# A cross-attention and expert kernel: PE's middle batches written out, the experts' halves cut by ScalarE and VectorE piece by piece

## The chip, the cores and the metric

The kernel runs on one core of a Trainium2 chip. Times are device microseconds of one execution. TensorE is PE, VectorE is DVE, ScalarE is ACT, GpSimd is POOL and SyncE is SP. Each engine has its own instruction queue, works in that order, and meets the others only at semaphores. DMAs are issued from SP, POOL and ScalarE.

## The reference, cut to what matters

Four batches of 512 rows (x) attend to four contexts of 1024 rows; then each row goes through the best two of eight experts.

```python
q = feature_map(layernorm(x) @ Wq.T); gate = sigmoid(layernorm(x) @ Wg.T + bg)
k, v = split(ctx @ Wkv.T); k = feature_map(k)        # where(t > 0, t + 1, exp(t)), 16 heads of 32
attn = (q @ (k.T @ v)) / (q . sum(k) + 1e-6)         # per head
x = x + (attn * gate) @ Wo.T
w, sel = top_k(layernorm(x) @ Wr, 2); w = softmax(w)
x = x + sum over e of gate_e * (layernorm(x) @ We[e] + be[e])
```

All of it is in 32-bit floats, with widths of 512 and expert weights `We` of 8 x 512 x 512.

## The kernel before, in words

PE multiplies numbers that are split in two halves: a high half (a copy into a type that PE takes at a higher rate) and a low half (the number less its high half). Each product is three matmuls per 128 of the inner size: high by high, high by low, low by high (`three`, lines 1092 to 1100). So each operand is cut once: ScalarE copies the high half, DVE subtracts for the low half (`high` and `low`, L637 and L805). A projection of 128 rows is 12 matmuls.

The batches run in order. `keys(b, before_)` goes through the 8 context tiles of batch b: PE turns the tile (step T), multiplies for keys and values (step P), and adds to the key-value summary (step KV). Between these stand steps of the batch before: its second norm's rows are turned (T of kind z), the router's logits are made (L), and a prefix count gives each row its place (K). Towards the end the next x tiles are turned (T of kind x). `queries(b)` goes through query projections (Q), gates (G), attention (A, L1184), output projection (O). The lists KEYS and QUERIES set this order, and PE, ScalarE and DVE all follow the same list. PE runs keys(0), then a loop of three passes over queries(b) and keys(b + 1) (L1205), then queries(3), written out. ScalarE, DVE, POOL and SP have loops of three passes at the same place.

ScalarE, at a P step of values in `keys`, copies v (L678), and may then write rows of a norm (`norm_x`, `norm_x2`, L647). DVE, at that place, takes statistics of x in tiles 2 and 3, and goes on to `pick_two` (L, ending in L845) and `rank_two` (K, L851 to L858), whose last result is called slot.

POOL computes the powers for both norms (`scale`, L499), sends each tile's normalized rows to the experts' lists in DRAM (`scatter`, two indirect DMAs, L492), and prepares the experts' weights. Expert 0 is cut into PE's resident weights R. Experts 1 to 7 can't go there yet, as R still holds the attention's weights; each is loaded in halves to `e_raw`, cut into `aux` by a copy of 128 x 1024 (L530) and a subtract (L532), and stored in DRAM (L536). Expert 1 is cut ahead of the loop, experts 2 and 3 in the first pass, and so on, in four `cut_to_dram` per pass, three ahead of and between the scales and scatters and one at the end. When all 14 stores are in (wx_stored), SP loads the halves of experts 1, 2, 3 and on into R (L374), writes pads into the lists, and loads the first expert tiles.

Then the expert tiles run: per tile of 128 rows PE turns it (L1164) and multiplies it by its expert's halves; the results go to DRAM, are gathered per row and added to x.

Of the kernel before, what the change touches and what calls it, by code (L numbers as in the profile page):

```python
# [5 lines left out]
F32 = mybir.dt.float32  # L6
# [4 lines left out]
ALU = mybir.AluOpType  # L11
# [3 lines left out]
P = 128  # L15
# [5 lines left out]
def xattn_moe_kernel(nc, x, ctx_in, wq_t, wg_t, bg, wkv_t, wo_t, wr, we, be, out):  # L21
# [36 lines left out]
    with ExitStack() as stack:  # L58
# [3 lines left out]
        def sem(name):  # L62
            return stack.enter_context(nc.semaphore(name))
# [123 lines left out]
        e_loaded = [sem(f"e_loaded{i}") for i in range(2)]  # L187
        wx_loaded = [sem(f"wx_loaded{e}") for e in range(1, E)]
        wx_low, wx_stored = sem("wx_low"), sem("wx_stored")
        consts, zeroed = sem("consts"), sem("zeroed")  # L190
        w_high, w_low = sem("w_high"), sem("w_low")
        e_high, we_ready = sem("e_high"), sem("we_ready")
# [109 lines left out]
        def res_tile(c):  # L302

            return x2r[:, bass.ds(c, 1), :].rearrange("p a d -> p (a d)")

        block = stack.enter_context(nc.Block())


        @block.sync
        def _(sp):  # L310
# [63 lines left out]
                sp.dma_start(R[:, 2 * e:2 * e + 2, :, :].rearrange("p a k d -> p (a k d)").bitcast(F32), wx_dram[e, :, :]).then_inc(wx_loaded[e - 1], 16)  # L374

            PAIRS = (FIRST[1] - 3) // 2
            sp.wait_ge(wx_stored, 16 * 2 * (E - 1))
            sp.wait_ge(SEMS["v"], nth("v", B - 1, ST - 1))
            load_halves(1)
            load_halves(2)  # L380
# [54 lines left out]
        def _(pool):  # L435
# [51 lines left out]
            def scatter(g, b, t):  # L487

                pool.wait_ge(SEMS["slot"], nth("slot", b, t))
                passed()  # L490
                for j in range(2):
                    nc.gpsimd.indirect_dma_start(out=xs_dram[g][:, :], out_offset=bass.IndirectOffsetOnAxis(ap=xidx[:, t, j:j + 1], axis=0),  # L492
                                                 in_=xn[t], in_offset=None).then_inc(scattered[t], 16)
# [11 lines left out]
                pool.dma_start(e_raw[:, 2 * h:2 * h + 2, :],  # L505
                               we[e, h * 2 * P:(h + 1) * 2 * P, :].rearrange("(k p) f -> p k f", p=P)).then_inc(e_loaded[h], 16)

            def load_expert_at(e, h):

                pool.dma_start(e_raw[:, 2 * h:2 * h + 2, :],  # L510
                               we[bass.ds(e, 1), h * 2 * P:(h + 1) * 2 * P, :].rearrange("a (k p) f -> p (a k) f", p=P)).then_inc(e_loaded[h], 16)

            def cut_first(h):

# [8 lines left out]
            def cut_to_dram(e, h):  # L523

                ks = slice(2 * h, 2 * h + 2)
                u = 2 * e - 2 + h
                pool.wait_ge(e_loaded[h], 16 * e + 16)
                pool.wait_ge(wx_stored, 16 * u)
                passed()
                nc.gpsimd.tensor_copy(aux[:, 0:2, :], e_raw[:, ks, :]).then_inc(e_high, 1)  # L530
                pool.wait_ge(e_high, 2 * e + h + 1)
                nc.gpsimd.tensor_tensor(aux[:, 2:4, :], e_raw[:, ks, :], aux[:, 0:2, :].bitcast(F32),  # L532
                                        ALU.subtract).then_inc(wx_low, 1)
                pool.wait_ge(wx_low, u + 1)
                passed()
                pool.dma_start(wx_dram[bass.ds(e, 1), :, :].rearrange("x p (a k d) -> p (x a) k d", a=2, k=KT)[:, :, ks, :],  # L536
                               aux[:, :, :].rearrange("p (a k) d -> p a k d", a=2).bitcast(F32)).then_inc(wx_stored, 16)
# [8 lines left out]
            load_expert(1, 1)  # L546
            cut_to_dram(1, 0)
            cut_to_dram(1, 1)
            start, per = n_step[0], TT + 1
            with pool.Fori(0, B - 1) as b:  # L550
                n_step[1:] = [per, b]
                load_expert_at(2 * b + 2, 0)
                load_expert_at(2 * b + 2, 1)
                cut_to_dram(2 * b + 2, 0)
                load_expert_at(2 * b + 3, 0)
                cut_to_dram(2 * b + 2, 1)
                load_expert_at(2 * b + 3, 1)
                for t in range(TT):
                    scale(1, t, 1, "_x2", b, t)
                cut_to_dram(2 * b + 3, 0)  # L560
                scatter(0, b, 0)
                scatter(0, b, 1)
                scale(0, 0, TT, "_x", b + 1, 0)
                scatter(0, b, 2)
                scatter(0, b, 3)
                cut_to_dram(2 * b + 3, 1)
                assert n_step[0] == start + per
            n_step[:] = [start + per * (B - 1), 0, 0]

            last = B - 1  # L570
# [47 lines left out]
        def _(act):  # L618
# [37 lines left out]
            def norm_x2(b, t):  # L656
                act.wait_ge(SEMS["scale_x2"], nth("scale_x2", b, t))
                if t >= 2:
                    act.wait_ge(SEMS["t_a"], nth("t_a", b, t))
                norm(1, t, "x2n", b, x2[:, t, :])  # L660

            def keys(b, before_):
                for step, kind, i in KEYS:
                    if before_ is None and (step, i) in CHUNKS and kind in ("", "z"):
                        high_w(CHUNKS[step, i])
                    elif step == "T":
                        high(kind, b if kind != "z" else before_, i)
                    elif step == "P" and kind == "k":
                        act.wait_ge(SEMS["k"], nth("k", b, i))
                        act.wait_ge(SEMS["kv"], nth("kv", b, i - 2))  # L670
                        nc.scalar.activation(khat[:, i % 2, :], pj_bank("expk", i)[:, :], ACT.Relu)  # L671

                        act.wait_ge(SEMS["khat"], nth("khat", b, i - 2)) if i >= 2 else act.wait_ge(SEMS["qhat"], nth("qhat", b, i - 2))
                        nc.scalar.activation(expk[:, i % 2, :], pj_bank("expk", i)[:, :], ACT.Exp).then_inc(SEMS["expk"], 1)  # L674
                    elif step == "P":
                        act.wait_ge(SEMS["v"], nth("v", b, i))
                        act.wait_ge(SEMS["kv"], nth("kv", b, i - 2))
                        nc.scalar.copy(vones[:, i % 2, :, 0:HD], pj_bank("v_copied", i)[:, :].rearrange("p (g c) -> p g c", g=HEADS)).then_inc(SEMS["v_copied"], 1)  # L678
                        if i == 0 and before_ is not None:
                            norm_x2(before_, TT - 1)  # L680
                        if i in (4, 5):
                            norm_x(b, i - 4, before_)
                        if i == 6:
                            norm_x(b, 2, before_)
                            norm_x(b, 3, before_)
                    elif step == "L":
                        exp_gap(before_, i)
# [22 lines left out]
            def high_m(m, slot):  # L710
                act.wait_ge(MOE["t_m"], mth(m))
                if m is FIRST_TILE:
                    act.wait_ge(wx_stored, 16 * 2 * (E - 1))
                act.wait_ge(MOE["m_done"], mth(m - 2))
                nc.scalar.copy(xsT_hi[:, slot, :, :], tp[slot][:, :, :]).then_inc(MOE["h_m"], 1)  # L715

# [58 lines left out]
        def _(dve):  # L775
# [85 lines left out]
            def keys(b, before_):  # L861
                for step, kind, i in KEYS:
                    if before_ is None and (step, i) in CHUNKS and kind in ("", "z"):
                        low_w(CHUNKS[step, i])
                    elif step == "T" and kind != "z":
                        low(kind, b, i)
                    elif step == "P" and kind == "k":
                        dve.wait_ge(SEMS["expk"], nth("expk", b, i))

                        nc.vector.scalar_tensor_tensor(khat[:, i % 2, :], expk[:, i % 2, :], 1.0, khat[:, i % 2, :],  # L870
                                                       ALU.min, ALU.add).then_inc(SEMS["khat"], 1)
                    elif step == "P":
                        if i in (2, 3):
                            stats_x(b, 2 * i - 4)
                            stats_x(b, 2 * i - 3)
                    elif step == "L":
                        pick_two(before_, i, pj_bank("logit_copied", i))
                    elif step == "K":
                        rank_two(0, before_, i, pj_bank("ranked", i))
                dve.wait_ge(SEMS["kv"], nth("kv", b, ST - 1))  # L880
                for a, n, c0 in ((0, HD, 0), (HD, 1, P)):
                    own = mask[:, c0:c0 + HG * n].rearrange("p (a c e) -> p a c e", a=1, e=n).broadcast_to((P, G, HG, n))
                    each_head = kvp[:, :, a:a + n].rearrange("p g (c e) -> p g c e", c=1).broadcast_to((P, G, HG, n))
                    last = nc.vector.tensor_tensor(kvbd[:, :, c0:c0 + HG * n].rearrange("p g (c e) -> p g c e", e=n), each_head, own, ALU.mult)
                last.then_inc(SEMS["kvbd"], 1)
# [181 lines left out]
        def _(pe):  # L1067
# [134 lines left out]
            turn("c", 0, 0, ctx_raw[:, 0, 0, :])  # L1202
            keys(0, None)
            pe.wait_ge(w_low, 5 * KT)
            with pe.Fori(0, B - 1) as b:  # L1205
                queries(b)
                keys(b + 1, b)
            queries(B - 1)
# [76 lines left out]
```

## Time and profile before

| | before |
|---|---|
| median of three timed runs | 627.38 us (624.67 to 627.81) |
| profiled execution | 625.68 us, its span 624.1 us, mean granted clock 0.958 |
| PE matmul busy | 552.2 us, 88% |
| DVE, ScalarE, POOL busy | 51%, 32%, 27% |
| keys(0) | up to about 64 us |
| the loop's three passes | about 64 to 381 us |
| queries(3), then the expert tiles | from 381 us on |

A share of busy time is an average over stages. Where PE is busy its pace still depends on the granted clock, given as a share of full speed; where it is idle, the profile names the instruction that released it, or "issue" when no other engine did. Since matmuls are pipelined, a matmul's duration is longer than the distance to the next.

### The profile page before, as it was taken

What the parts mean: (1) busy time and instruction counts of PE and PEld (TensorE: products, weight loads), DVE (VectorE), ACT (ScalarE), POOL (GpSimd) and SP (SyncE); (2) the same over time, 40 slices, a digit from 0 to 9 for tenths busy, and PEclk for the clock granted to TensorE, in tenths of its full rate; (3) what the DMA queues carried; (4) which work ended last, traced back from release to release, by engine and by line L of the source; (5) the groups of instructions that cost most, each with busy time, mean ns of one, the idle gap of its engine ahead of it and who ended that gap; (6) DMA issues with size and microseconds to landing.
All of it is one profiled execution on the core that took longest, in us unless ns stands there. A gap on an engine that the chain in (4) does not pass through costs nothing.

```text
span 624.1 us, 12946 instructions
## 1 busy us (share of the span) xinstructions
PE 552.2 (88%) x4192; PEld 447.5 (72%) x4193; DVE 321.2 (51%) x857; ACT 198.3 (32%) x348; POOL 166.7 (27%) x193
## 2 busy tenths in 40 slices
PE   6999997999789999969999999994999999979750
PEld 4777786778668877858887787883677888757540
DVE  4553384365316637522764644772566444427653
ACT  5455322434423353433244353432111111101100
POOL 3015644314550121554030250010112000064414
PEclk9999998999979999998999999997999999997995
DMA  8703253612541051355024127769856568688956
GB/s 266 290 36 135 102 199 139 237 68 104 204 146 58 31 206 68 133 175 200 3 82 189 51 86 308 265 229 422 334 194 209 166 208 276 197 262 267 403 189 185
DMA packets 44450, 114.25 MB, mean 183 GB/s; under 512 B 4976, under 2 KB 4976, under 8 KB 43504
## 3 DMA queue, kind: packets, MB, share of 16 engines
q1 hardware_dynamic: 24240, 57.43, 26.7%
q0 software_dynamic: 11232, 39.85, 17.9%
q10 hardware_dynamic: 8928, 16.26, 6.9%
q8 instruction: 36, 0.59, 0.4%
q14 instruction: 14, 0.11, 0.1%
HBM read 66.86 MB, written 46.66 MB: 182 GB/s over the span
## 4 chain that ended last, share of the span: by engine, by line
PE 67%; issue 7%; DMA 7%; POOL 3%; DVE 2%; ACT 1%; another core or an unknown queue 1%; POOLq 0%; DVEq 0%; ACTq 0%; SPq 0%
PE pj L1097 19%; PE pj L1099 18%; PE pj L1098 18%; PE tp L1089 4%; DMA khat<-xs 4%; PE tp L1164 3%; PE pj L1184 2%; PE kvb L1156 1%; POOL aux L532 1%; DMA wraw<-in_L_ffn_We_dram 1%; DMA we_halves<-aux 1%; PE pj L1106 1%; DVE R L805 1%; DMA num<-y,gidx 1%
## 5 line engine op out<-in xcount | busy, mean ns | idle before, releaser
L1097 PE MATMUL pj<-R 128*128 128x512 f32 x448 | 187.1, 418 | 23.2 <-issue 11.9
L1099 PE MATMUL pj<-R 128*128 128x512 f32 x448 | 178.6, 399 | 0.0
L1098 PE MATMUL pj<-R 128*128 128x512 f32 x448 | 178.4, 398 | 0.0
L1097 PEld LDWEIGHTS pj<-R 128*128 128x128 f32 x448 | 86.2, 192 | 41.2 <-issue 12.9
L1099 PEld LDWEIGHTS pj<-R 128*128 128x128 f32 x448 | 86.1, 192 | 19.8
L1098 PEld LDWEIGHTS pj<-R 128*128 128x128 f32 x448 | 86.6, 193 | 15.7
L1097 PE MATMUL pj<-R,aux 128*128 x184 | 78.2, 425 | 9.3 <-DVE aux L809 4.6
L1099 PE MATMUL pj<-R,aux 128*128 x184 | 73.5, 399 | 0.0
L1098 PE MATMUL pj<-R,aux 128*128 x184 | 73.5, 399 | 0.0
L715 ACT CAST aux<-tp 128x512 fp32r<-128x512 f32 x46 | 26.9, 585 | 125.7 <-PE tp L1164 104.9
L870 DVE SCALAR_TENSOR_TENSOR khat<-buf,khat 128x512 f32<-128x512 f32 x32 | 27.6, 863 | 58.7 <-ACT buf L674 52.4
L805 DVE TENSOR_TENSOR R<-tp,R 128x512 fp32r<-128x512 f32 x64 | 43.8, 685 | 25.4 <-ACT R L637 25.4
L499 POOL TENSOR_TENSOR rstd<-rstd,mhalf 128x1 f32<-128x1 f32 (+1 forms) x20 | 13.4, 668 | 139.5 <-DVE rstd L823 139.4
L1097 PEld LDWEIGHTS pj<-R,aux 128*128 128x128 f32 x184 | 35.7, 194 | 18.6 <-issue 12.6
L492 POOL DMA_INDIRECT xs<-normed,xidx x16 | 15.9, 991 | 104.9 <-DVE xidx L858 102.4
L597 POOL DMA_INDIRECT qhat<-y,gidx x16 | 15.2, 950 | 100.0 <-issue 77.8
L809 DVE TENSOR_TENSOR aux<-tp,aux 128x512 fp32r<-128x512 f32 x46 | 31.7, 689 | 18.8 <-ACT aux L715 15.2
L1099 PEld LDWEIGHTS pj<-R,aux 128*128 128x128 f32 x184 | 35.7, 194 | 7.7
L1098 PEld LDWEIGHTS pj<-R,aux 128*128 128x128 f32 x184 | 35.8, 195 | 6.1
L637 ACT CAST R<-tp 128x512 fp32r<-128x512 f32 x64 | 37.7, 589 | 6.7 <-PE tp L1089 6.3
L1164 PE MATMUL tp<-ident,khat 128*128 128x128 f32 x184 | 28.6, 279 | 11.3 <-DMA khat<-xs 9.4
L671 ACT ACTIVATE khat<-pj 128x512 f32<-128x512 f32 x32 | 19.1, 598 | 57.8 <-PE pj L1099 57.8
(160 smaller groups left out, 681.6 us busy)
## 6 DMA issues: line engine op xcount, KB each, us to landing
we_halves<-aux POOLq DMA_DIRECT2D x14, 1024.0 KB, 5.0
R<-we_halves SPq DMA_DIRECT2D x7, 2048.0 KB, 11.4
khat<-xs SPq DMA_DIRECT2D x46, 256.0 KB
wraw<-in_L_ffn_We_dram POOLq DMA_DIRECT2D x16, 512.0 KB, 6.4
buf<-in_ctx_dram SPq DMA_DIRECT2D x15, 512.0 KB, 3.5
y<-kvbd ACTq DMA_DIRECT2D x23, 256.0 KB
y<-zeros ACTq DMA_DIRECT2D x23, 256.0 KB
wraw<-in_x_dram SPq DMA_DIRECT2D x4, 1024.0 KB, 7.7
```

The source lines that it names most:

```text
L492: nc.gpsimd.indirect_dma_start(out=xs_dram[g][:, :], out_offset=bass.IndirectOffsetOnAxis(ap=xidx[:, t, j:j + 1], axis=0), in_=xn[t], in_o ...
L637: nc.scalar.copy(dst, src).then_inc(SEMS["h_" + kind], 1)
L671: nc.scalar.activation(khat[:, i % 2, :], pj_bank("expk", i)[:, :], ACT.Relu)
L715: nc.scalar.copy(xsT_hi[:, slot, :, :], tp[slot][:, :, :]).then_inc(MOE["h_m"], 1)
L805: nc.vector.tensor_tensor(lo, tp_bank("l_" + kind, i)[:, :, :], hi.bitcast(F32), ALU.subtract).then_inc(SEMS["l_" + kind], 1)
L809: nc.vector.tensor_tensor(xsT_lo[:, slot, :, :], tp[slot][:, :, :], xsT_hi[:, slot, :, :].bitcast(F32), ALU.subtract).then_inc(MOE["l_m"], 1)
L870: nc.vector.scalar_tensor_tensor(khat[:, i % 2, :], expk[:, i % 2, :], 1.0, khat[:, i % 2, :], ALU.min, ALU.add).then_inc(SEMS["khat"], 1)
L1089: last = nc.tensor.transpose(bank[:, k, :], src[:, k * P:(k + 1) * P], ident[:, :])
L1097: nc.tensor.matmul(bank[:, :], s_hi(k), m_hi(k), start=(k == 0), stop=False)
L1098: nc.tensor.matmul(bank[:, :], s_hi(k), m_lo(k), start=False, stop=False)
L1099: last = nc.tensor.matmul(bank[:, :], s_lo(k), m_hi(k), start=False, stop=(k == KT - 1))
L1164: last = nc.tensor.transpose(tp[slot][:, k, :], xs_raw[:, slot, k * P:(k + 1) * P], ident[:, :])
```

## The change

Four things are done. PE's loop of three passes is written out, so that its code for queries(0) to keys(3) stands three times in a row. POOL no longer cuts experts 2 to 7: each is loaded in four pieces of 128 x 512 to `e_raw`, ScalarE copies a piece's high half to `aux` at each context tile's v step, and DVE subtracts the low half at the same step, so eight pieces (two experts) per batch. POOL loads the pieces, stores each one's two halves, and tells by `piece_free` when a half of `aux` may be written again: piece i + 1 is freed in `store_piece(i)`, when the store of piece i - 1 has landed. SP's and ScalarE's waits for wx_stored become waits for the two stores of expert 1 and for the pieces' stores. The loops of the other engines stay.

```diff
+        def staged(i, half):
+            return aux[:, 2 * (i % 2) + half, :]
...
-            sp.wait_ge(wx_stored, 16 * 2 * (E - 1))
+            sp.wait_ge(wx_stored, 32)
+            for s in range(2):
+                sp.wait_ge(piece_stored[s], 16 * KT * (B - 1))
             sp.wait_ge(SEMS["v"], nth("v", B - 1, ST - 1))
...
+            def load_piece(e, k):
+                pool.dma_start(e_raw[:, k, :], we[bass.ds(e, 1), k * P:(k + 1) * P, :].rearrange("a p f -> p (a f)")).then_inc(piece_loaded[k], 16)
+            def store_piece(b, i):
+                if i >= 1:
+                    pool.wait_ge(piece_stored[(i - 1) % 2], b * 16 * KT + 16 * ((i + 1) // 2))
+                    pool.sem_inc(piece_free, 1)
+                pool.wait_ge(piece_low, b * ST + i + 1)
+                passed()
+                pool.dma_start(wx_dram[bass.ds(2 * b + 2 + i // KT, 1), :, :]
+                               .rearrange("x p (a k d) -> p (x a) k d", a=2, k=KT)[:, :, i % KT, :],
+                               aux[:, 2 * (i % 2):2 * (i % 2) + 2, :].bitcast(F32)).then_inc(piece_stored[i % 2], 16)
...
+            pool.wait_ge(wx_stored, 32)
+            pool.sem_inc(piece_free, 1)
             start, per = n_step[0], TT + 1
             with pool.Fori(0, B - 1) as b:
                 n_step[1:] = [per, b]
-                load_expert_at(2 * b + 2, 0)
-                load_expert_at(2 * b + 2, 1)
-                cut_to_dram(2 * b + 2, 0)
-                load_expert_at(2 * b + 3, 0)
-                cut_to_dram(2 * b + 2, 1)
-                load_expert_at(2 * b + 3, 1)
+                pool.sem_inc(piece_free, 1)
+                for k in range(KT):
+                    load_piece(2 * b + 2, k)
                 for t in range(TT):
                     scale(1, t, 1, "_x2", b, t)
-                cut_to_dram(2 * b + 3, 0)
-                scatter(0, b, 0)
-                scatter(0, b, 1)
-                scale(0, 0, TT, "_x", b + 1, 0)
-                scatter(0, b, 2)
-                scatter(0, b, 3)
-                cut_to_dram(2 * b + 3, 1)
+                for i in range(ST):
+                    if 2 <= i < 2 + TT:
+                        scatter(0, b, i - 2)
+                    if i == 3:
+                        scale(0, 0, TT, "_x", b + 1, 0)
+                    store_piece(b, i)
+                    if i < KT:
+                        load_piece(2 * b + 3, i)
+                pool.wait_ge(piece_stored[1], b * 16 * KT + 16 * KT)
...
                             norm_x2(before_, TT - 1)
+                        if before_ is not None:
+                            act.wait_ge(piece_loaded[i % KT], before_ * 32 + 16 * (i // KT + 1))
+                            act.wait_ge(piece_free, before_ * ST + i + 1)
+                            nc.scalar.copy(staged(i, 0), e_raw[:, i % KT, :]).then_inc(piece_high, 1)
                         if i in (4, 5):
                             norm_x(b, i - 4, before_)
...
                             stats_x(b, 2 * i - 3)
+                        if before_ is not None:
+                            dve.wait_ge(piece_high, before_ * ST + i + 1)
+                            nc.vector.tensor_tensor(staged(i, 1), e_raw[:, i % KT, :], staged(i, 0).bitcast(F32), ALU.subtract).then_inc(piece_low, 1)
                     elif step == "L":
...
-            with pe.Fori(0, B - 1) as b:
+            for b in range(B - 1):
                 queries(b)
                 keys(b + 1, b)
```

## Rows read from the trace of the kernel before

**Rows 1.** The page, part 4: shares of the chain that ended last, by engine.

```profile
PE 67%; issue 7%; DMA 7%; POOL 3%; DVE 2%; ACT 1%; another core or an unknown queue 1%; POOLq 0%; DVEq 0%; ACTq 0%; SPq 0%
```

**Rows 2.** Timeline of PE (start, us, what, idle before): first query projections, batches 1 to 3.

```profile
174.06 0.79 PE L1097 MATMUL pj<-R 128*128 128x512 f32 x1 [6.15 <-issue]
...
280.36 0.79 PE L1097 MATMUL pj<-R 128*128 128x512 f32 x1 [5.70 <-issue]
...
381.45 0.50 PE L1097 MATMUL pj<-R 128*128 128x512 f32 x1 [0.66 <-DVE R L805]
```

**Rows 3.** Windows (from:to, us, busy by engine, PEclk, DMA), query projections to attention.

```profile
63.83:77.56 13.73, 13.73 (x61) 11.21 (x61) 4.12 (x6) 5.63 (x9) 8.51 (x7) 1.00 0.31 115
174.06:190.15 16.09, 16.09 (x61) 13.07 (x62) 2.82 (x4) 5.63 (x9) 6.75 (x6) 0.84 0.55 195
280.36:296.20 15.84, 15.84 (x60) 12.94 (x61) 3.70 (x4) 5.63 (x9) 6.58 (x6) 0.86 0.55 193
381.45:395.18 13.73, 13.73 (x60) 11.37 (x61) 8.10 (x26) 5.63 (x9) 0.00 (x0) 1.00 0.80 316
```

**Rows 4.** Timeline of the loop's first pass: expert 1's last store, second norm, PE.

```profile
77.36 0.68 POOL L536 DMA_DIRECT2D we_halves<-aux  x1 [0.61 <-POOL aux L532]
...
91.84 0.14 DVE L823 TENSOR_SCALAR rstd<-mv 128x1 f32<-128x1 f32 x1
...
100.83 0.68 POOL L499 TENSOR_TENSOR rstd<-rstd,mhalf 128x1 f32<-128x1 f32 x1
...
103.88 0.72 PE L1097 MATMUL pj<-R 128*128 128x512 f32 x1 [3.77 <-DVE R L805]
```

**Rows 5.** Timeline of PE: key projections of context tile 1, batches 1 to 3.

```profile
116.33 0.50 PE L1097 MATMUL pj<-R 128*128 128x512 f32 x1 [1.42 <-DVE R L805]
...
223.19 0.50 PE L1097 MATMUL pj<-R 128*128 128x512 f32 x1 [1.44 <-DVE R L805]
...
329.24 0.50 PE L1097 MATMUL pj<-R 128*128 128x512 f32 x1 [1.44 <-DVE R L805]
```

**Rows 6.** Timelines of POOL and DVE ahead of the second of these.

```profile
219.60 2.38 POOL L532 TENSOR_TENSOR aux<-wraw,aux 128x1024 fp32r<-128x1024 f32 x1
...
220.66 1.87 DVE L870 SCALAR_TENSOR_TENSOR khat<-buf,khat 128x512 f32<-128x512 f32 x1 [3.26 <-ACT buf L674]
```

**Rows 7.** Lines L626 and L796 (duration ns min/median/max): attention's weights cut.

```profile
L626 ACT CAST R<-wraw x12: 603/618/622, 4.5 to 49.2; 128x512 fp32r<-128x512 f32 x12
...
L796 DVE TENSOR_TENSOR R<-wraw,R x12: 680/693/694, 5.1 to 49.9; 128x512 fp32r<-128x512 f32 x12
```

**Rows 8.** Window around the second row of rows 5.

```profile
216.00:228.00 12.00, 10.56 (x53) 8.53 (x52) 4.30 (x9) 6.36 (x11) 4.86 (x5) 1.00 0.87 307
```

**Rows 9.** Page, part 6 (us to landing), and the landings of tile xs.

```profile
buf<-in_ctx_dram SPq DMA_DIRECT2D x15, 512.0 KB, 3.5
...
DMA to landing us min/median/max: 2.0/3.4/7.1
```

**Rows 10.** Timelines of DVE, PE and POOL, batch 2's keys, tiles 2 to 4.

```profile
241.54 0.16 DVE L858 SCALAR_TENSOR_TENSOR xidx<-idf,rank_t 128x2 uint32<-128x2 f32 x1
...
245.54 0.17 DVE L829 COPY lg<-pj 128x8 f32<-128x8 f32 x1
...
249.10 0.16 DVE L858 SCALAR_TENSOR_TENSOR xidx<-idf,rank_t 128x2 uint32<-128x2 f32 x1
...
249.04 0.60 PE L1089 MATMUL tp<-ident,buf 128*128 128x128 f32 x4
...
256.15 0.60 PE L1089 MATMUL tp<-ident,buf 128*128 128x128 f32 x4
...
250.08 0.96 POOL L492 DMA_INDIRECT xs<-normed,xidx  x1 [5.14 <-DVE xidx L858]
...
252.33 1.05 POOL L499 TENSOR_TENSOR rstd<-rstd,mhalf 128x4 f32<-128x4 f32 x1
```

**Rows 11.** Timeline of SP's queue: the first loads of expert halves.

```profile
379.64 13.34 SPq L374 DMA_DIRECT2D R<-we_halves  x3
```

More of the change, by code:

```diff
@@ L189, in xattn_moe_kernel @@
         wx_low, wx_stored = sem("wx_low"), sem("wx_stored")
+        piece_loaded = [sem(f"piece_loaded{k}") for k in range(KT)]
+        piece_stored = [sem(f"piece_stored{s}") for s in range(2)]
+        piece_high, piece_low, piece_free = sem("piece_high"), sem("piece_low"), sem("piece_free")
         consts, zeroed = sem("consts"), sem("zeroed")
@@ L506, in load_expert @@
                                we[e, h * 2 * P:(h + 1) * 2 * P, :].rearrange("(k p) f -> p k f", p=P)).then_inc(e_loaded[h], 16)
-            def load_expert_at(e, h):
-                pool.dma_start(e_raw[:, 2 * h:2 * h + 2, :],
-                               we[bass.ds(e, 1), h * 2 * P:(h + 1) * 2 * P, :].rearrange("a (k p) f -> p (a k) f", p=P)).then_inc(e_loaded[h], 16)
+            def load_piece(e, k):
[9 more added lines that the diff above has]
+                               aux[:, 2 * (i % 2):2 * (i % 2) + 2, :].bitcast(F32)).then_inc(piece_stored[i % 2], 16)
             def cut_first(h):
@@ L712, in high_m @@
                 if m is FIRST_TILE:
-                    act.wait_ge(wx_stored, 16 * 2 * (E - 1))
+                    for s in range(2):
+                        act.wait_ge(piece_stored[s], 16 * KT * (B - 1))
                 act.wait_ge(MOE["m_done"], mth(m - 2))
```

## The prediction

> **What bounds the kernel now.** I read the chain of waits first. It is PE for two thirds of the span; "issue", time in which an engine waits for nothing that the profile shows, is 7%, and POOL 3% [rows 1]. So I looked for the places where PE itself stands still, with the timeline of PE over the four batches. In the middle of the kernel there are four kinds of loss.
>
> At two turns of PE's loop, from batch 1 to 2 and from 2 to 3, PE idles 6.15 and 5.70 us and the releaser is "issue". At the third boundary, where PE leaves the loop and runs on into code that stands once, the same instruction waits 0.66 us, for DVE [rows 2]. The reader is to see that the inputs were there in all three cases and only the jump back differs.
>
> After the two turns PE runs slowly. From the first query projection to the first attention matmul it needs 16.09 and 15.84 us, with granted clocks of 0.84 and 0.86, a mix of the two levels 1.2 and 2.4 GHz; behind the third boundary it needs 13.73 us at 1.00 [rows 3].
>
> In the first pass of the loop PE stands 3.77 us at 103.88 [rows 4]. The inputs of the second norm were ready for tile 0 at 91.84, but POOL's power (L499) for it runs at 100.83: POOL was cutting expert 2 and does its work in order. ScalarE waited for it, and ScalarE's next copy is the one PE needed.
>
> One smaller place is at tile 1 of each batch's keys: 1.42, 1.44 and 1.44 us for DVE's low half [rows 5]. DVE was late since its khat instruction took 1.87 us while POOL's subtract ran (219.60 to 221.98) [rows 6]; a DVE pass of that size over two SBUF inputs takes 0.69 alone (L796) [rows 7].
>
> **The change part by part.** The sum is made against the profiled execution, 625.68 us (span 624.1); the three timed runs have their median at 627.38, 0.3% above it.
>
> (a) PE's loop written out. The distance from tile 1's key projection to the next batch's first query projection is 174.06 - 116.33 = 57.73, 280.36 - 223.19 = 57.17, and without a turn 381.45 - 329.24 = 52.21 [rows 2, 5]. Two turns go: 5.52 + 4.96 = 10.5 us gained. What is late next is DVE's low half of the last x tile, as at 381.45.
>
> (b) The clock after the turns: (16.09 - 13.73) + (15.84 - 13.73) = 4.5 us gained [rows 3]. It needs the idle time that is left at the boundary to be short. An idle of 1.44 us left the granted clock at 1.00 in the stretch 216 to 228 [rows 5, 8]; the boundary will have about 1.2 (below).
>
> (c) POOL's cutting leaves the path of the second norm. In the first pass, A0 (the first attention matmul) to tile 1's key projection takes 116.33 - 77.56 = 38.77 us, in the second 223.19 - 190.15 = 33.04 [rows 3 to 5], where the stretches of rows 3 end at each A0. New in front of the first norm are a wait for expert 1's two stores and four piece loads: the last store is issued at 77.36, and even with 7.1 us, the longest landing of the transfers into xs, it is in at 84.5 [rows 4, 9]; four issues of 0.7 us, as that store's, make 87.3, before 91.84. Gained: 5.7 us, and the cover is 4.5 us thick.
>
> (d) khat of tile 0 no longer meets POOL's subtract: 1.87 - 0.69 = 1.2 us in each of three batches, of the 1.44 that PE waits there [rows 5 to 7]. Bounds 0 and 1.44 each; I take 1.2, so 3.5 us.
>
> (e) What is added on ScalarE and DVE. Each context tile of batches 1 to 3 gets one copy (0.62 us, as L626) and one subtract (0.69 us, as L796) [rows 7], 24 of each, 15 and 17 us in all. Both engines have idle time in every tile, so the length alone costs nothing but at the last tile, where copy and subtract stand ahead of the last x tile's halves: about 0.65 us per boundary. The order is what costs. ScalarE waits in its queue for piece_free, and behind it stand norm_x, the next relu, exp and high half. Piece i+1 is freed by POOL in store_piece(i), which for i = 2 to 5 stands behind scatter i-2, and for i = 3 behind the power for the next x as well. The scatter waits for DVE's slot, and DVE's pick_two and rank_two stand behind its own piece. That is a ring. One turn of it: slot to first scatter 250.08 - 249.26 = 0.82; two scatters 252.33 - 250.08 = 2.25; copy 0.62; subtract 0.69; pick_two and rank_two 249.26 - 245.54 = 3.72; about 8.1 us [rows 7, 10]. A tile of PE takes 256.15 - 249.04 = 7.11 us [rows 10]. The ring turns three times, for slots 1 to 3, with the power (1.05 us) and the short product behind it once; at slot 3 no pick_two is left.
>
> Followed on the second pass's clock, with (d) taken off (tile 1's key projection at 222.0): slot 0 at 241.1 (241.70 before [rows 10], less 1.2, plus a subtract of 0.6 to the next start); 0.82 + 2.25 later, with a semaphore, piece 3 is free at 244.2, wanted behind v's copy at 243.3. Copy, subtract and DVE's 3.72 make slot 1 at 249.25; scatters and power free piece 4 at 253.75, wanted at 251.75. The same again gives slot 2 at 258.8. Behind it come khat and DVE's low half of tile 6, to 260.1; PE is ready for that half at 259.15 (256.15 less 1.2, plus 4.2 for the v projection and the small steps) and waits 1.0 us. Piece 5 is free at 261.95, wanted at 258.9; copy, subtract and rank_two alone, a third of the 3.72, make slot 3 at 264.5, and piece 6 is free at 267.65. Then norm_x 3 waits for scatter 3's landing, issue 266.6 plus 3.4 us (the median of the transfers into xs, 2.0 to 7.1) [rows 9], so 270.0. Behind it ScalarE has seven instructions in a row until the last x tile's high half ends at 274.35; DVE's low half ends at 275.2, and PE's first query projection starts there, after 1.2 us of idle. That is 53.25 us after 222.0, against 52.21: 1.04 us lost per batch. The lower bound is 0 (landing at 2.0 and every wait hidden), the upper 1.04 + (7.1 - 3.4) = 4.7. Stores of pieces are in the queues beside that scatter, so I take 1.5 each, 4.5 us in three batches.
>
> [...]
>
> (f) The last piece is cut after the last batch's last tile. Its subtract ends at 274.5, about 0.7 before PE's first query projection; issue and landing of 512 KB, 0.8 + 3.5 us [rows 9], put the first load of expert halves at 3.6 us behind that projection. Before it was issued at 379.64, 1.8 us ahead of 381.45 [rows 2, 11]: 5.4 us later. It moves past nothing in SP's order; the third load waits for the query projections in any case, and the pads behind it for the planner. Bounds 0 and 5.4; I take 0.5, as SP's issues and not the bytes set when the pads end.
>
> Sum: -10.5 - 4.5 - 5.7 - 3.5 + 4.5 + 0.5 = -19.2, so 606.5 us.
>
> **The rivals.**
> The ring is dearer: scatter 3 lands late in every batch, 4.7 instead of 1.5 us. For it: 7.1 us occurs [rows 9], and stores run beside. Against: it needs the worst landing three times. 606.5 + 9.6 = 616.
>
> The written-out code waits too: if PE's "issue" time belongs to fetching code and not to the jump, (a) and (b) stay and the time is 621.5. Against: PE runs past 381.45 into new code with 0.66 us of wait [rows 2].
>
> [...]
>
> The expert halves delay the first expert tiles by all of 5.4 us: 611.5.
>
> Not faster: the ring again, from the point where a turn takes 10 us instead of 8.1. ScalarE, held at piece_free, then gives tile i+1's high half after PE wants it, in four tiles of each batch. Per turn 1.9 us more, times 12, is 23 us, and the time 629, slower. It would take scatters of about 2 us each instead of 0.96, or stores of 512 KB that take over 11 us to land (a piece waits for the store two before it, so the landing has nearly two tiles) against 3.5 [rows 9]. I see nothing for it but that three engines now wait for each other in order.
>
> **How the numbers follow.** The forecast has 0.60, with its own range of 602 to 611; dear ring 0.12; port 0.06; written-out code 0.08; late halves 0.05; not faster 0.09. The predicted time is the forecast's, 606.5. Low end: 4.3 for (d) and nothing for (e) and (f), 625.7 - 25.0 = 600.7, so 601. High end: the dear ring plus the 0.3% by which the timed median lies above the profiled run, 618. Above lie the written-out rival and most of the slower one, 0.16, and little below. Half a per cent, 3 us, is what a measurement tells from no change here. The rivals but the last are faster by more than that: 0.91; the last splits into 0.03 within it and 0.06 slower.
>
> **What would show it.** (a) PE's "issue" idle of 5 to 6 us gone at the two boundaries, with about 1.2 us for DVE in its place. (b) Granted clock 1.00 behind them, 13.7 us to A0. (c) No idle of 3.77 us in the first pass, and POOL's power within a microsecond or so of DVE's result. (d) khat of tile 0 at 0.69. (e) ScalarE idle before the copies of pieces 3 to 6, growing to piece 5, released by POOL; PE idle about 1 us at tile 6's key projection. (f) First halves issued 3 to 4 us behind the query projection, the first expert tile no later against it. It is wrong if tile 1 to query projection is much above 53.3, if (a)'s idle stays, or if the stretch from 381.45 on grows by more than 1 us.

## The result, and the profile after

The changed kernel takes 608.26 us (median of 10 runs, 604.44 to 612.68) against 626.2 before (10 runs): a ratio of 0.972, with an interval of 0.9685 to 0.9757. The profiled execution took 608.56 us, with a span of 607.0 against 624.1. It was predicted faster, at 606.5.

Here is the timeline of PE at the places of two of the four kinds of loss: the first query projections of batches 1 to 3, and the key projection of tile 1 in the second pass.

```profile
163.65 0.51 PE L1125 MATMUL pj<-R 128*128 128x512 f32 x1 [1.30 <-DVE R L830]
...
263.44 0.50 PE L1125 MATMUL pj<-R 128*128 128x512 f32 x1 [1.29 <-DVE R L830]
...
363.19 0.50 PE L1125 MATMUL pj<-R 128*128 128x512 f32 x1 [1.29 <-DVE R L830]
...
209.24 0.50 PE L1125 MATMUL pj<-R 128*128 128x512 f32 x1 [0.26 <-DVE R L830]
```

The 6.15 and 5.70 us of "issue" [rows 2] are gone; in their place stands a wait for DVE of 1.3 us, at all three boundaries alike. The wait at tile 1 fell from 1.44 [rows 5] to 0.26.

The windows from the query projections to the attention (span of time, busy by engine, PEclk, DMA):

```profile
163.65:177.39 13.74, 13.74 (x61) 11.38 (x62) 3.40 (x6) 5.63 (x9) 2.86 (x5) 1.00 0.32 114
263.44:277.20 13.76, 13.76 (x61) 11.39 (x62) 3.40 (x6) 5.63 (x9) 2.86 (x5) 1.00 0.32 114
363.19:376.92 13.73, 13.73 (x60) 11.37 (x61) 8.10 (x26) 5.63 (x9) 0.69 (x1) 1.00 0.79 307
```

All three now take what the last alone took [rows 3], at a granted clock of 1.00. In the first pass POOL loads four pieces and is there for the second norm 0.3 us after DVE's result; it was 9 us late [rows 4], and PE's stall of 3.77 us is gone. And tile 0's khat takes 0.69 us, since POOL computes nothing beside it [rows 6]:

```profile
83.23 2.38 POOL L519 DMA_DIRECT2D wraw<-in_L_ffn_We_dram  x4 [5.08 <-issue]
91.81 0.57 POOL L508 TENSOR_TENSOR rstd<-rstd,mhalf 128x1 f32<-128x1 f32 x1 [6.20 <-DVE rstd L848]
...
207.90 0.69 DVE L895 SCALAR_TENSOR_TENSOR khat<-buf,khat 128x512 f32<-128x512 f32 x1 [3.25 <-ACT buf L694]
```

From here on a pass is the stretch between the first attention matmuls (A0) of two batches. The three passes took 112.6, 106.1 and 99.0 us before and take these now; the fourth row is the rest of the kernel, 228.9 before:

```profile
77.50:177.38 99.88, 96.72 (x865) 79.30 (x865) 56.30 (x172) 44.11 (x78) 25.85 (x39) 1.00 0.41 148
177.38:277.18 99.80, 96.63 (x866) 79.17 (x864) 56.22 (x172) 44.00 (x78) 23.00 (x34) 1.00 0.36 127
277.18:376.93 99.75, 96.64 (x866) 79.16 (x865) 60.91 (x192) 43.99 (x78) 20.79 (x30) 1.00 0.39 143
376.93:607.00 230.07, 186.61 (x1045) 150.38 (x1043) 121.18 (x288) 38.36 (x67) 44.38 (x49) 0.92 0.75 258
```

Two passes got shorter, by 12.7 and 6.3 us. The third, which had no turn and no stall to lose, got longer by 0.8 us although it too won 1.2 us at tile 1. So about 2 us per pass came in, and that is the part worth finding. Two places hold most of it: 0.64 us more at the boundary (1.30 for 0.66), and the summary step in tile 3, where PE halts and the profile names "issue" and no other engine:

```profile
230.67 0.23 PE L1184 MATMUL kvb<-buf,khat 128*32 128x33 f32 x2 [0.20 <-issue]
231.41 0.27 PE L1184 MATMUL kvb<-buf,khat 128*32 128x33 f32 x4 [0.50 <-issue]
232.16 0.51 PE L1184 MATMUL kvb<-buf,khat 128*32 128x33 f32 x26 [0.48 <-issue]
```

Before there was one such halt, of 0.48 us. PE's turning step for tile 5 now follows that for tile 4 after 9.17 us instead of 8.45.

The ring of waits that the prediction priced is almost absent. ScalarE's copies of pieces 3 and 4 (L704):

```profile
230.58 0.62 ACT L704 CAST aux<-wraw 128x512 fp32r<-128x512 f32 x1
...
240.72 0.62 ACT L704 CAST aux<-wraw 128x512 fp32r<-128x512 f32 x1 [0.90 <-POOLq L525]
```

Piece 4 alone waits, 0.90 us. The copy of piece 3 starts at 230.58, while the scatters that stand ahead of its release in POOL's queue are not done; the row of the second starts only at 230.71:

```profile
229.35 1.05 POOL L501 DMA_INDIRECT xs<-normed,xidx  x1 [9.96 <-DVE xidx L883]
230.71 1.00 POOL L501 DMA_INDIRECT xs<-normed,xidx  x1 [0.31 <-issue]
231.71 0.77 POOL L528 DMA_DIRECT2D we_halves<-aux  x1
```

### The profile page after: what moved, and what is told of

Its sections match the earlier page's. It is cut to its first block, busy times and chain, and to the rows that moved or that the text cites. A ratio compares the mean times of both kernels' runs of the same rounds, so it can differ in the third digit from the quotient of the medians.

```text
span 607.0 us, 13050 instructions
## 1 busy us (share of the span) xinstructions
PE 546.9 (90%) x4192; PEld 443.6 (73%) x4193; DVE 329.5 (54%) x881; ACT 210.8 (35%) x372; POOL 138.7 (23%) x193
## 4 chain that ended last, share of the span: by engine, by line
PE 77%; DMA 7%; issue 5%; SPq 4%; DVE 3%; ACT 1%; POOL 1%; another core or an unknown queue 1%; DVEq 0%; POOLq 0%; ACTq 0%
PE pj L1125 22%; PE pj L1127 21%; PE pj L1126 21%; PE tp L1117 5%; DMA khat<-xs 4%; PE tp L1192 3%; PE kvb L1184 2%; PE pj L1212 2%; DMA bias<-in_L_xattn_bg_dram 1%; PE pj L1134 1%; SPq L372 1%; DVE R L830 1%; DMA num<-y,gidx 1%; ACT L694 1%
## 5 line engine op out<-in xcount | busy, mean ns | idle before, releaser
L1125 PE MATMUL pj<-R 128*128 128x512 f32 x448 | 184.0, 411 | 8.6 <-DVE R L830 7.3
L1127 PE MATMUL pj<-R 128*128 128x512 f32 x448 | 176.1, 393 | 0.0
L1126 PE MATMUL pj<-R 128*128 128x512 f32 x448 | 175.6, 392 | 0.0
L1125 PEld LDWEIGHTS pj<-R 128*128 128x128 f32 x448 | 84.6, 189 | 25.5 <-DVE R L830 9.2
L1127 PEld LDWEIGHTS pj<-R 128*128 128x128 f32 x448 | 84.5, 189 | 18.9
L1126 PEld LDWEIGHTS pj<-R 128*128 128x128 f32 x448 | 84.9, 189 | 16.2 <-issue 0.9
L740 ACT CAST aux<-tp 128x512 fp32r<-128x512 f32 x46 | 26.9, 585 | 126.6 <-PE tp L1192 106.1
L1125 PEld LDWEIGHTS pj<-R,aux 128*128 128x128 f32 x184 | 35.9, 195 | 18.2 <-issue 11.8
L895 DVE SCALAR_TENSOR_TENSOR khat<-buf,khat 128x512 f32<-128x512 f32 x32 | 22.8, 712 | 39.9 <-ACT buf L694 38.5
L617 POOL DMA_INDIRECT qhat<-y,gidx x16 | 16.5, 1032 | 98.9 <-issue 76.4
L1192 PEld LDWEIGHTS tp<-ident,khat 128*128 128x128 f32 x184 | 22.5, 142 | 19.0 <-DMA khat<-xs 11.8
L698 ACT COPY buf<-pj 128x512 f32<-128x512 f32 x32 | 18.8, 586 | 46.9 <-PE pj L1127 46.9
```

Source lines behind the costliest of these rows:

```text
L617: nc.gpsimd.indirect_dma_start(out=yg[slot][j], out_offset=None, in_=y_dram[g][:, :], in_offset=bass.IndirectOffsetOnAxis(ap=gidx[:, slot, ...
L1125: nc.tensor.matmul(bank[:, :], s_hi(k), m_hi(k), start=(k == 0), stop=False)
L1126: nc.tensor.matmul(bank[:, :], s_hi(k), m_lo(k), start=False, stop=False)
L1127: last = nc.tensor.matmul(bank[:, :], s_lo(k), m_hi(k), start=False, stop=(k == KT - 1))
L1192: last = nc.tensor.transpose(tp[slot][:, k, :], xs_raw[:, slot, k * P:(k + 1) * P], ident[:, :])
```

## The experiments

**PE's loop written out, nothing else.** Edit to the kernel before:

```diff
-            with pe.Fori(0, B - 1) as b:
+            for b in range(B - 1):
```

> The kernel before, with PE's loop written out and nothing else. If the parts add: the two idle times of 6.15 and 5.70 us and the slow clock behind them go, 10.5 + 4.5 us, so about 611 us against 626; the idle of 3.8 us in the first pass and the 1.4 us at tile 1's key projection stay. Rival: POOL's cutting, which the turns had covered, becomes late in the later passes too, and less than half of the 15 us is gained (619 or more).

Measured: 614.58 us, ratio 0.980 (0.974 to 0.986). Both turns and the slow clock behind them are gone, yet the three passes take 108.95, 100.11 and 99.05 us, 9.5 us less than before and not 15. Two things ate most of the rest.

The first lies ahead of any turn. In the first pass PE's stall grew from 3.77 to 5.58 us, and the stretch behind it, to tile 1's key projection, from 12.45 to 13.33, at a granted clock of 0.77 instead of 0.86. POOL's copy of expert 2 had waited for the load of its weights until 87.73 instead of 85.42. The edit does not touch that load; nothing here shows that it delays it.

The second comes with the edit. At the attention matmuls that end the first two passes PE waits for 1.37 and 0.87 us, where it did not wait before. DVE's last qhat is late there, and POOL's subtract runs beside it:

```profile
183.94 2.37 POOL L532 TENSOR_TENSOR aux<-wraw,aux 128x1024 fp32r<-128x1024 f32 x1
...
184.03 2.83 DVE L926 SCALAR_TENSOR_TENSOR qhat<-buf,qhat 128x512 f32<-128x512 f32 x1 [2.03 <-ACT buf L703]
...
186.96 1.14 PE L1184 MATMUL pj<-kvbd,qhat 128*128 128x132 f32 x8 [1.37 <-issue]
```

qhat, two SBUF inputs and 128 x 512, needs 0.69 us alone; here it ends at 186.86, about 0.6 us behind POOL's instruction. PE's own row says only "issue"; DVE's row beside it tells why. In the kernel before, the last qhat of that batch ran at 188.75, after POOL's subtract had ended at 183.49, and took 0.69 us. So the rival was right in kind, POOL's cutting becomes late in a new place once the turns are gone, but that costs 2.2 of the 15 us and not half.

The time fell by 12.4 us against the kernel before on the same chip, more than the passes, as the profiled run took 226.2 us behind the last of them instead of 228.9; that stretch varies from run to run (last run below).

**The pieces alone, PE's loop kept.** Edit to the changed kernel: the reverse of that diff.

> The changed kernel with PE's loop kept as a loop. If the parts add: the first pass's stall (5.7 us) and 1.2 us at each tile 1 go, some 2 us come back between the keys and at the end, and the two turns stay at 5 to 6 us with the granted clock at 0.84 to 0.86 behind them: 618 to 621 us. Rival: the pieces on ScalarE and DVE cost what they save, and it stays within 1% of 626.

Measured: 617.78 us, ratio 0.987 (0.980 to 0.993), just below the range of the first theory; the interval reaches into the rival's 1%, so the passes have to decide. They take 104.41, 105.38 and 99.81 us: 8.0 us less than before, all of it in the first. PE's idle at the turns stays, 1.3 to 2.0 us shorter than before, and so does what it does to the clock:

```profile
166.41 0.50 PE L1125 MATMUL pj<-R 128*128 128x512 f32 x1 [4.18 <-issue]
...
271.04 0.79 PE L1125 MATMUL pj<-R 128*128 128x512 f32 x1 [4.43 <-issue]
...
373.20 0.51 PE L1125 MATMUL pj<-R 128*128 128x512 f32 x1 [1.29 <-DVE R L830]
```

```profile
166.00:168.00 2.00, 1.59 (x5) 1.26 (x6) 0.00 (x0) 0.00 (x0) 0.00 (x0) 0.70 0.16 51
168.00:170.00 2.00, 2.00 (x6) 1.61 (x5) 0.00 (x0) 0.00 (x0) 1.61 (x3) 0.50 0.29 63
```

With the same engines ahead of it, PE waits 4.2 to 4.4 us at a turn and 1.3 at the boundary without one, and of the three boundaries only the two turns have the clock fall behind them, to its lower level, 1.2 GHz. That is the turn, shown by itself. In the passes the two parts nearly add, 9.5 + 8.0 against 18.2 together, but that is in part chance. The loop alone lost some 2.7 us in the first pass to the late load. And where a turn is kept, the pieces' price does not show: from tile 1's key projection to the next query projection it takes 57.13 and 57.44 us here, 57.73 and 57.17 before; at the boundary without a turn it takes 54.22 for 52.21.

**The ring closed by hand.** Edit to the changed kernel:

```diff
                         scatter(0, b, i - 2)
+                        pool.wait_ge(scattered[i - 2], b * 32 + 32)
```

POOL now waits until both scatters of a tile have landed. That is longer than the ring of the prediction, which counted their 2.25 us in POOL's queue and no landing.

> The changed kernel, where POOL also waits, ahead of store_piece(2) to (5), until scatter i - 2 has landed. Theory: the ring that the prediction priced is not closed in the changed kernel, since POOL's queue runs ahead of its scatters and frees a piece when they are issued and not when they end; so ScalarE waited 0.9 us for piece 4 alone. Closed by hand, a turn takes 10 us or more against 7.3 per tile: ScalarE then waits for pieces 3 to 6, each wait longer, and each batch loses 5 to 8 us: 623 to 632. Rival: the waits are hidden whatever they are, as PE has other work; below 612.

Measured: 636.38 us, ratio 1.013 (1.007 to 1.018): slower than before, by little but outside the interval. ScalarE's copies of pieces 3 to 6 in the second pass (L705 there):

```profile
240.77 0.62 ACT L705 CAST aux<-wraw 128x512 fp32r<-128x512 f32 x1 [2.96 <-POOLq L525]
...
252.49 0.62 ACT L705 CAST aux<-wraw 128x512 fp32r<-128x512 f32 x1 [5.53 <-POOLq L525]
...
263.67 0.62 ACT L705 CAST aux<-wraw 128x512 fp32r<-128x512 f32 x1 [7.07 <-POOLq L525]
...
271.70 0.62 ACT L705 CAST aux<-wraw 128x512 fp32r<-128x512 f32 x1 [4.28 <-POOLq L525]
```

A wait more in POOL's queue, and pieces 4 and 5 come 11 to 12 us after the one before, where PE's tiles take 7.3. The waits grow up to piece 5, as a ring makes them; piece 6, with no pick ahead of it, waits less. The passes take 106.8 to 108.2 us, 7 to 8.5 more than in the changed kernel, at the upper end of the theory's 5 to 8, and the time lies above its range since the rest took 234 us, 4 more. So a ring with the landing in it exists and this is its price; the changed kernel is spared it because POOL does not wait for its scatters there. The shorter ring of the prediction, with POOL waiting for the end of its two instructions alone, was not built.

**DVE's subtract behind the ranks.** Edit to the changed kernel, tiles 1 to 6 (`cut_low` is the wait and the subtract):

```diff
-                        if before_ is not None:
+                        if before_ is not None and i in (0, ST - 1):
+                            cut_low(before_, i)
...
+                    elif step == "KV" and before_ is not None and 1 <= i + 1 < ST - 1:
+                        cut_low(before_, i + 1)
```

> The changed kernel with DVE's subtract of tiles 1 to 6 moved behind pick_two and rank_two of the same tile. Theory: PE's idle times named issue inside the summary step of tile 3 (0.2 + 0.5 + 0.5 us, against 0.5 before) come from DVE's later picks, which PE's queue waits for; then they shrink to about 0.5, tile 1 to query projection takes 53.4 instead of 54.2, and the time is 605 to 607. Rival: they belong to that place in the code; 54.2 and about 608 stay.

Measured: 604.38 us, ratio 0.964 (0.958 to 0.970); passes of 98.84, 98.89 and 98.73 us, 0.9 to 1.0 less each. The halts in tile 3's summary step shrink from 1.2 us to 0.8 in all; the theory had 0.5:

```profile
229.99 0.26 PE L1190 MATMUL kvb<-buf,khat 128*32 128x33 f32 x3 [0.28 <-issue]
230.77 0.48 PE L1190 MATMUL kvb<-buf,khat 128*32 128x33 f32 x23 [0.51 <-issue]
```

In the run with the ring closed, that step halted twice in tile 3 and three times in tile 4, each time for about 0.5 us; there the pick that PE needs in tile 4 stands behind piece 3, the first that is held up. So in these runs the halts come with DVE's lateness. What in PE's queue makes them, in pieces of 0.5 us, no run here shows.

**Expert halves loaded early.** Edit to the changed kernel:

```diff
             for s in range(2):
-                sp.wait_ge(piece_stored[s], 16 * KT * (B - 1))
+                sp.wait_ge(piece_stored[s], 16 * KT * (B - 2))
...
             load_tile(0, 3, 1)
+            for s in range(2):
+                sp.wait_ge(piece_stored[s], 16 * KT * (B - 1))
             load_halves(6)
```

> The changed kernel, where SP waits for the stores of the first two batches' pieces only before it loads the halves of experts 1 to 5, and for the last batch's ahead of expert 6. Theory: the first load goes out with the last value projection again, 4 to 5 us earlier, but SP's issues and the planner set when the first expert tile comes, so the stretch from the last query projection to the end stays within 2 us of the changed kernel's 243.8, and the time within 0.5%. Rival: the later loads cost the 1.2 us by which that stretch grew, and more on other runs; then it falls to 242 or less and 606.

Measured: 608.34 us, ratio 0.972 (0.966 to 0.979), against 608.63 for the changed kernel on the same chip. The first load goes out 2.4 us ahead of the last query projection, where it went 3.3 us behind, and from that projection to the end it takes 244.0 us for 243.8. Nothing is gained, so step (f) costs nothing that can be seen beside a spread of some 2 us.

**The last piece behind the last x tile.** Edit to the changed kernel: for i = 7 copy and subtract move from the v step to the next step KV, behind x tile 3's halves.

> The changed kernel with the cut of each batch's last piece behind the last x tile's halves on both engines. Theory: the idle time of PE ahead of each first query projection goes from 1.30 to 0.66 us, 1.9 us in all, 606.3. Rival: the later store of the last piece holds POOL at its pass's end and SP's first load, and gives it back; 608.

The idle at the three boundaries is 0.66 us, as expected, and the passes take 99.31, 99.08 and 99.51 us. The time is 609.68 us, ratio 0.973 (0.968 to 0.979): the 1.5 us gained there do not show, since the rest of the kernel took 231.7 us in the profiled run. The place is clear, the time is not. The rival, that the later store gives the gain back behind the last batch, is not excluded: SP's first load went out 4.5 us behind the projection instead of 3.3.

**The three together.**

> The three together: subtracts behind the ranks, the last piece behind the last x tile, halves loaded early. If they add: 3.0 us from the subtracts, 1.9 us from the last piece, 0 to 1 us from the loads, so 602 to 604 against 608 for the changed kernel, and tile 1 to query projection at 52.6. Rival: the loads of experts' halves beside the last batch's stores slow both, and it is no better than with the subtracts moved alone, 605.

Measured: 602.68 us, ratio 0.9646 (0.960 to 0.970), with passes of 98.33, 98.12 and 98.22 us. They add in the passes: 1.6 us less in each than in the changed kernel. The median beats both kernels, 626.68 and 608.63 on the same chip. Against the subtracts moved alone, 604.38 on another chip, only the passes show a gain, 0.5 to 0.8 us each.

**The changed kernel once more.**

> The changed kernel as it is, beside the others on one chip: 608 us, with the same idle times in the middle (1.30 us at the three projections, two halts of 0.5 us in tile 3's summary step). Its stretch from the last query projection to the end tells how much of 243.8 against 242.65 before is scatter: theory, more than 1 us.

Measured: 608.63 us, ratio 0.972 (0.968 to 0.977). The middle repeats to 0.1 us in its idle times. From the last query projection to the end it took 604.5 - 363.38 = 241.1 us; the first profile had 243.8, before 242.65. That stretch waits for DMAs, and it varies by more than 2 us between runs of one program, so the 1.2 us by which it seemed to grow mean nothing.

## Why the prediction was right, and where it was not, point by point

(a) held. With the loop alone written out, the distance from tile 1's key projection to the query projection is 52.23, 52.18 and 52.17 us at the three boundaries: 5.50 and 4.99 us less than at the turns before, 10.5 in all, and "issue" is gone. The run with the loop kept shows that it was the turn. The Trainium skill, "Runtime: NRT & Kernel Launch", section "Instruction fetch mechanics", says that a taken branch out of the fetched window makes the sequencer fetch the target before it goes on. The traces agree with the direction: 4.2 to 6.2 us of idle time at a turn back over a whole batch, 0.7 to 1.3 where the code runs on, and those for DVE.

(b) held: 16.09 + 15.84 - 13.74 - 13.76 = 4.4 us, 4.5 predicted. An idle of 1.30 us left the granted clock at 1.00; one of 4.18 us did not, as the window of the run with the loop kept shows (0.50).

(c) and (d) held: A0 to tile 1's key projection is 109.45 - 77.50 = 31.95 us in the first pass, 6.8 less, of which 1.2 belong to (d); in the third 31.86 for 33.04, 1.2 less, as predicted for (d). The wait for expert 1's stores and the four loads ended at 85.6; 87.3 was reckoned.

(e) failed in how it comes about, and was off by a third in size. Tile 1 to query projection takes 54.2, 54.2 and 54.15 us, where 53.7 stood in the sum (53.25 walked plus the margin): 5.9 us lost in three batches instead of 4.5. The prediction named "much above 53.3" as a sign of being wrong; it is 0.9 above. The step that failed is "Piece i+1 is freed by POOL in store_piece(i), which for i = 2 to 5 stands behind scatter i-2". It stands behind it in the queue, but the release goes out when the scatter has been issued, not when it ends; only the power ahead of piece 4 is waited for, by `link`. So the 2.25 us of scatters were not in the turn, pieces 3, 5 and 6 never waited, and PE hardly did at tile 6's key projection (0.22 us of "issue", where 1.0 for DVE was predicted).

What took their place, of the 2.0 us per batch: 0.64 us at the boundary, as reckoned there, and gone when the last piece is moved; the rest is lost in tile 3 (0.7 us) and in tiles 4 and 5 (some 0.7). With DVE's subtracts moved behind its picks 0.9 to 1.0 us of it goes, so that much is DVE's order: the subtract delays the picks. Some 0.4 us stay open. That a ring which did not close and an order which was not priced come to sums so near is luck.

(f): the first load went out at 366.53, 3.3 us behind the projection, 3.6 predicted; its cost, 0.5 taken, is not to be told from nothing. The last stretch grew by 1.2 us in the first profile, past the prediction's sign of 1 us, and was 1.5 us shorter than before in the second.

With (a) as measured by itself, and (e) as what is left of the same distance, the sum of the terms is -10.5 - 4.4 - 5.7 - 3.5 + 5.9 = -18.2 us, and A0 of the last batch moved from 395.18 to 376.93, by 18.25. The stretch behind it took 1.15 us more, which leaves the 17.1 between the spans.

The rivals: the dear ring did not come; the written-out code does not wait; the halves cost nothing that can be seen. The slower case needs one more wait in POOL's queue, for each scatter's landing, and with that wait the time is 636. "Port" in the list of chances stands for a scatter that is held up by one of DVE's subtracts, 8 us in all; the holding up came, in one scatter per batch (below), but its cost did not. What the prediction left out is that its parts lean on each other: without the pieces, 2.2 us of what (a) and (b) give would have gone to POOL's subtract beside DVE's qhat, and with the turns kept, (e) would have cost nothing at two of the three boundaries.

POOL and DVE hold each other up in both directions. POOL's subtract held a DVE instruction with two SBUF inputs for 2.83 us instead of 0.69, above. The Trainium skill, "SBUF — State Buffer", section "SBUF: two separate sides", says that the two engines share a pair of ports as an exclusive lock, which a VectorE instruction with two SBUF inputs and a GpSimd instruction that reads SBUF cannot hold together. The trace agrees: the qhat that started 0.09 us behind POOL's subtract ended 0.55 us behind its end. The other way, in all three batches, the second scatter of row tile 2 started inside one of DVE's subtracts and took 1.46 to 1.49 us; the other scatters took 0.97 to 1.06, also those beside which such an instruction started later. No other engine is seen to wait for it. In the second batch:

```profile
247.88 1.48 POOL L501 DMA_INDIRECT xs<-num,xidx  x1 [0.30 <-issue]
...
247.80 0.69 DVE L903 TENSOR_TENSOR aux<-wraw,aux 128x512 fp32r<-128x512 f32 x1 [0.77 <-ACT aux L704]
```

## What to carry to other kernels

Compare each pass of a loop with a copy of the same code that stands outside it: the difference in PE's idle time, and in the clock behind it, is the price of the turn. When work is added to engines that take turns in order, ask what stands behind it in each queue, and put it last: with six of the eight subtracts behind the picks, a batch took 0.9 to 1.0 us less than with all ahead of them. And ask of every release in a queue whether it waits for the end of what stands ahead of it or for its issue alone.

## What the runs showed that was not expected

POOL's queue increments a semaphore while a scatter issued ahead of it still runs (piece 3's copy at 230.58, the scatters until 231.71). A scatter that starts inside a DVE instruction with two SBUF inputs takes half as long again (1.46 to 1.49 us for 0.97 to 1.06). PE can halt in the midst of a run of small matmuls for 0.5 us at a time with its inputs long there, in these runs more often where DVE's picks for a step ahead of them were later: one halt before, two after, five in tiles 3 and 4 with the ring closed; the cause stays open. And a repair on one engine moves its work beside another's: with the loop alone written out, DVE's last qhat met POOL's subtract, and PE waited 1.37 us where it had not waited before.
